# Relation masks moved from VectorE to GpSimd, another PSUM bank for one transpose, and new stage orders in a fused two-layer graph kernel

**Trace summary.** One profiled execution on the slowest core, in us unless ns is written; L12 is line 12 of the kernel. 1 busy time (PEld: TensorE's weight loads), 2 busy tenths in 40 slices (PEclk: granted clock), 3 DMA queues, 4 the chain that ended last, 5 costly groups with the idle time before them and its releaser, 6 DMA issues.

```text
span 3716.5 us, 90602 instructions
## 1 busy us (share of the span) xinstructions
PE 3579.1 (96%) x31744; PEld 2772.1 (75%) x31744; DVE 3300.1 (89%) x7556; ACT 2581.2 (69%) x7043; POOL 833.5 (22%) x778
## 2 busy tenths in 40 slices
PE   5899999999999999999999999999999999999996
PEld 4677777777777777777777777777777777777775
DVE  3899999999999999999999999999999999999984
ACT  4677777677777777777777767776767777777762
POOL 0121221221222222222212212212212222222221
PEclk7999999999999999999999999999999999999998
DMA  3010110110100100101101101101101001011000
GB/s 108 15 35 17 34 34 17 34 34 17 34 28 23 34 19 31 34 17 34 34 17 34 34 17 34 34 17 34 34 17 34 25 26 34 17 34 34 17 29 9
DMA packets 113440, 107.94 MB, mean 29 GB/s; under 512 B 9216, under 2 KB 113152, under 8 KB 113408
## 3 DMA queue, kind: packets, MB, share of 16 engines
q1 hardware_dynamic: 110736, 107.51, 9.1%
q10 hardware_dynamic: 2672, 0.01, 0.0%
HBM read 90.71 MB, written 16.78 MB: 29 GB/s over the span
## 4 chain that ended last, share of the span: by engine, by line
PE 88%; ACT 6%; issue 2%; DVE 2%; POOL 0%; DMA 0%; ACTq 0%; SPq 0%; POOLq 0%; DVEq 0%
PE G L730 24%; PE O L730 20%; PE SC L730 17%; PE T L730 11%; PE T L815 6%; PE S L730 6%; ACT SC L492 5%; PE G L736 2%; PE S L736 1%; DVE A L671 1%; PE T L736 1%; PE SC L736 1%; ACT oT L446 1%; PE SC L916 0%; ACT PT L439 0%
## 5 line engine op out<-in xcount | busy, mean ns | idle before, releaser
L671 DVE TENSOR_TENSOR A<-PT,M 128x2048 f32<-128x2048 f32 x512 | 1154.4, 2286 | 6.3 <-PE O L730 6.2
L347 POOL TENSOR_TENSOR rs_b<-ve_b,minus_half 128x2 f32<-128x2 f32 x128 | 88.9, 695 | 2106.0 <-DVE ve_b L552 2106.0
L431 ACT ACTIVATE P<-P 128x256 f32<-128x256 f32 x1024 | 515.1, 511 | 1.7 <-DVE P L593 0.9
L730 PE MATMUL O<-A,V 128*32 128x256 f32 x8192 | 495.7, 383 | 7.2 <-DVE V L644 4.7
L730 PE MATMUL G<-w_sb,gT 128*128 128x256 f32 x2048 | 483.4, 380 | 0.9 <-ACT gT L528 0.9
L492 ACT ACTIVATE SC<-SC,nb 128x256 f32<-128x256 f32 x1024 | 467.1, 464 | 7.0 <-DVE nb L649 7.0
L585 DVE CUSTOM_DVE_ANT_0 P<-SC,negm 128x256 f32<-128x256 f32 x1024 | 374.4, 420 | 85.6 <-issue 85.6
L730 PEld LDWEIGHTS G<-w_sb,gT 128*128 128x128 f32 x2048 | 370.8, 191 | 41.3 <-ACT gT L528 1.2
L439 ACT COPY PT<-T 128x512 f32<-128x512 f32 x512 | 307.3, 600 | 122.6 <-PE T L815 115.4
L730 PEld LDWEIGHTS O<-A,V 128*32 128x32 f32 x8192 | 241.7, 110 | 189.9 <-issue 46.4
L815 PE MATMUL T<-ident,P 128*128 128x128 f32 x2048 | 323.2, 281 | 61.1 <-ACT PT L439 57.2
(11 more groups left out here) (128 smaller groups left out, 7807.2 us busy)
## 6 DMA issues: line engine op xcount, KB each, us to landing
xT<-in_xT SPq DMA_DIRECT2D x64, 256.0 KB, 4.2
adj_in<-in_adj SPq DMA_DIRECT2D x64, 256.0 KB, 4.5
xTf<-in_xT SPq DMA_DIRECT2D x64, 256.0 KB, 2.8
adjT_in<-in_adjT SPq DMA_DIRECT2D x64, 256.0 KB, 3.0
xb<-in_x SPq DMA_DIRECT2D x64, 256.0 KB, 3.9
out_x<-r SPq DMA_DIRECT2D x64, 256.0 KB, 2.2
A<-in_L_gnn_Wv SPq DMA_DIRECT2D x4, 256.0 KB, 7.5
gT<-in_L_gnn_W SPq DMA_DIRECT2D x1, 1024.0 KB, 8.5
```

Of the source, the lines that this page charges most:

```text
L431: last = nc.scalar.activation(pb[:, 0:N], pb[:, 0:N], ACT.Exp, bias=pb[:, N:N + 1], scale=-1.0, accum_out=sum0[:, t, u:u + 1])
L671: nc.vector.tensor_tensor(A1[:, :, q, :, :], probs, M1[:, :, :, :], ALU.mult).then_inc(A1_ready, 1)
L730: return nc.tensor.matmul(out_, lhsT, rhs, start=start, stop=stop)
```

**Old kernel.**

| | before |
|---|---|
| median of the runs | 3722.26 us (3720.65 to 3726.45) |
| profiled execution, its own time | 3718.32 us |
| its span in the trace | 3716.5 us |
| PE busy | 3579.1 us, 96% |
| PE weight loads busy | 2772.1 us, 75% |
| DVE busy | 3300.1 us, 89% |
| ACT busy | 2581.2 us, 69% |
| POOL busy | 833.5 us, 22% |
| DMA | 107.94 MB, 29 GB/s over the span |

**Task.**

```python
# layer 0, heads H=8, DH=32
q, k, v = heads(x @ Wq), heads(x @ Wk), heads(x @ Wv)
e = einsum('whqd,whkd->whqk', q, k);  e = where(e >= 0, e, 0.2 * e)
attn = softmax(where(adj > 0, e, NEG));  h = einsum('whqk,whkd->whqd', attn, v)
out = layernorm(h, g1, b1);  out = concatenate([out, x]) @ Wffn.T
x1 = layernorm(out, g2, b2) + x
# layer 1, R=4 relations, FF=1024
q, k = x1 @ Wq + bq, x1 @ Wk + bk
attn = softmax(einsum('bhid,bhjd->bhij', q, k) / sqrt(dh))
for r in range(4):
    v_r = x1 @ Wv[r] + bv[r]
    mask = (adj == r)
    out = out + einsum('bhij,bhjd->bhid', attn * mask, v_r)
x2 = ln(x1 + out @ Wo + bo, g1, beta1)
result = ln(x2 + gelu(x2 @ W1 + b1) @ W2 + b2, g2, beta2)
```

**Patch.** Three things are changed. The four comparisons that build the masks of layer 1 go from VectorE's list to GpSimd's, with one tiny operation (`begun`, 128x2) ahead of them. The transposed x1 (stage x1) is written to bank S0 of layer 0 in place of SC[0]; so its wait on the score bank's readers goes, and the stage o0 of the next graph, which writes S0, waits until the copy's readers are done. And the lists of stages of all five engines are new.

```diff
--- before.py
+++ after.py
@@ -68,28 +68,28 @@
 
 ORDER_TEXTS = {
     "PE": """
-T0.3/1 A1.1.0/3 A1.1.1/3 R0.1/1 A1.1.2/3 A1.1.3/3 A0.0/1 Z1/3 v1.0/2 T0.4/1 S1.1/2 T0.5/1 W1/3 T0.6/1 T0.7/1
-v1.1/2 A0.1/1 H1.1/2 o0/1 X1/3 v1.2/2 T1.1/2 v1.3/2 N0/1 F1.0/3 L0.0/1 k0/0 F1.1/3 L0.1/1 q0/0 F1.2/3
-A1.0.0/2 A1.0.1/2 R0.0/0 v0/0 F1.3/3 x1/1 A1.0.2/2 A1.0.3/2 q1/1 k1/1 F2.0/3 S1.0/1 T0.0/0 F2.1/3 T0.1/0
-F2.2/3 H1.0/1 T0.2/0 F2.3/3 T1.0/1
+S1.1/2 T0.5/1 v1.0/2 T0.6/1 W1/3 T0.7/1 v1.1/2 A0.1/1 o0/1 H1.1/2 X1/3 v1.2/2 T1.1/2 v1.3/2 N0/1 F1.0/3 k0/0
+L0.0/1 q0/0 L0.1/1 F1.1/3 R0.0/0 v0/0 A1.0.0/2 A1.0.1/2 A1.0.2/2 A1.0.3/2 x1/1 T0.0/0 F1.2/3 q1/1 k1/1
+F1.3/3 T0.1/0 S1.0/1 F2.0/3 F2.1/3 F2.2/3 H1.0/1 F2.3/3 T1.0/1 A1.1.0/2 A1.1.1/2 T0.2/0 R0.1/0 T0.3/0
+A1.1.2/2 A0.0/0 A1.1.3/2 Z1/2 T0.4/0
 """,
     "DVE": """
-N0/1 x2/3 T1.0/2 T1.1/2 T1.2/2 m0/0 T1.3/2 F0/1 v1.3/2 V1/2 Y0/1 R0.0/0 R0.1/0 S0.0/0 S0.1/0 R0.2/0 R0.3/0
-x1/1 S0.2/0 T1.4/2 S0.3/0 T1.5/2 S1.0/1 S1.1/1 S1.2/1 S1.3/1 H1.0/1 T1.6/2 T1.7/2 m1/1 r2/3 R0.4/0 R0.5/0
-S0.4/0 S0.5/0 R0.6/0 R0.7/0 S0.6/0 S0.7/0 W1/2 Y1/3 S1.4/1 S1.5/1 v1.0/1 r1/2 S1.6/1 S1.7/1 H1.1/1 X1/2
-v1.1/1 O0/0 v1.2/1
+S1.6/2 v1.0/2 S1.7/2 r1/3 v1.1/2 H1.1/2 X1/3 O0/1 v1.2/2 N0/1 x2/3 T1.0/2 T1.1/2 T1.2/2 T1.3/2 m0/0 F0/1
+v1.3/2 R0.0/0 Y0/1 S0.0/0 R0.1/0 R0.2/0 R0.3/0 V1/2 S0.1/0 S0.2/0 x1/1 T1.4/2 T1.5/2 T1.6/2 S1.0/1 S1.1/1
+S1.2/1 S1.3/1 S0.3/0 H1.0/1 T1.7/2 r2/3 R0.4/0 R0.5/0 S0.4/0 S0.5/0 R0.6/0 R0.7/0 S0.6/0 Y1/3 S0.7/0 W1/2
+S1.4/1 S1.5/1
 """,
     "ACT": """
-k1/2 S0.2/1 T0.0/1 S1.0/2 S1.1/2 T0.1/1 S1.2/2 S1.3/2 H1.0/2 S0.3/1 T0.2/1 T1.0/2 T1.1/2 T1.2/2 T1.3/2
-T0.3/1 V1/3 o0.0/1 S0.4/1 S0.5/1 T0.4/1 S0.6/1 T0.5/1 S0.7/1 T0.6/1 S1.4/2 T0.7/1 S1.5/2 S1.6/2 o0.1/1
-H1.1/2 S1.7/2 X1/3 N0/1 F1.0/3 k0/0 F1.1/3 T1.4/2 T1.5/2 T1.6/2 T1.7/2 q0/0 F1.2/3 v0/0 x1/1 F1.3/3 S0.0/0
-S0.1/0 q1/1
+H1.0/2 S0.3/1 T1.0/2 T1.1/2 T1.2/2 T1.3/2 T0.2/1 T0.3/1 S0.4/1 o0.0/1 S0.5/1 T0.4/1 V1/3 S0.6/1 T0.5/1
+S0.7/1 T0.6/1 T0.7/1 S1.4/2 S1.5/2 o0.1/1 S1.6/2 H1.1/2 S1.7/2 X1/3 N0/1 F1.0/3 k0/0 T1.4/2 T1.5/2 T1.6/2
+q0/0 T1.7/2 F1.1/3 v0/0 S0.0/0 x1/1 T0.0/0 S0.1/0 F1.2/3 q1/1 k1/1 F1.3/3 S0.2/0 T0.1/0 S1.0/1 S1.1/1 S1.2/1
+S1.3/1
 """,
     "POOL": """
-F0/1 e0/1 Y0/1 r2/3 Y1/3 b1/1 r1/2 X1/2 O0/0
+Y1/3 b1/1 r1/2 X1/2 O0/0 F0/0 e0/0 Y0/0 m1/0 r2/2
 """,
     "SP": """
-load_xTf/1 load_adjT/1 load_x/1 load_xT/0 load_adj/0 Y1/3
+load_xT/0 load_adj/0 load_xTf/0 load_x/0 load_adjT/1 Y1/3
 """,
 }
 ORDERS = {engine: [(name.split(".")[0], *map(int, name.split(".")[1:]), int(lag))
@@ -131,6 +131,7 @@
                (("L0_gnn_g1", C), ("L0_gnn_b1", C), ("L1_gnn_bq", C), ("L1_gnn_bk", C), ("L1_gnn_b1", FC),
                 ("L1_gnn_g1", C), ("L1_gnn_beta1", C))}
         minus_half = sb("minus_half", [P, T])
+        begun = sb("begun", [P, T])
         held = sb("held", [P, U + 4])
         bqs = sb("bqs", [P, C])
 
@@ -372,6 +373,15 @@
                     pool.wait_ge(x1b_ready, n)
                 nc.gpsimd.tensor_tensor(x1[:, :, :], y0[:, :, :], xb[:, :, :], ALU.add).then_inc(x1_ready, 1)
 
+            def m1(n):
+                pool.wait_ge(adjT_loaded, 16 * (n + 1))
+                if later(n):
+                    pool.wait_ge(A1_ready, n * U)
+                nc.gpsimd.tensor_tensor(begun[:, :], minus_half[:, :], minus_half[:, :], ALU.mult)
+                for r in range(R):
+                    last = nc.gpsimd.tensor_scalar(M1[:, r, :, :], adjT_in[:, :, :], float(r), None, ALU.is_equal)
+                last.then_inc(mask_ready, 1)
+
             def b1(n):
                 pool.wait_ge(x1_ready, n + 1)
                 if later(n):
@@ -401,7 +411,7 @@
                 nc.gpsimd.tensor_tensor(out_tok[:, :, :], r2[:, :, :], vec("L1_gnn_beta2"), ALU.add)\
                     .then_inc(out_ready, 1)
 
-            all_graphs({"e0": e0, "O0": O0_, "F0": F0, "Y0": Y0, "b1": b1, "r1": r1_, "X1": X1, "r2": r2_, "Y1": Y1},
+            all_graphs({"m1": m1, "e0": e0, "O0": O0_, "F0": F0, "Y0": Y0, "b1": b1, "r1": r1_, "X1": X1, "r2": r2_, "Y1": Y1},
                        pool.Fori, ORDERS["POOL"])
 
         @block.scalar
@@ -467,7 +477,7 @@
                     act.wait_ge(wv1_loaded, 16 * R)
                     nc.scalar.copy(wv1h[:, :, :, :], wv1_in).then_inc(w1h_ready, 1)
                 act.wait_ge(xT1_psum, n + 1)
-                nc.scalar.copy(xh1[:, :, :], two(SC[0])).then_inc(xh1_ready, 1)
+                nc.scalar.copy(xh1[:, :, :], two(S0)).then_inc(xh1_ready, 1)
 
             def q1(n):
                 act.wait_ge(q1_psum, n + 1)
@@ -626,15 +636,7 @@
                         .then_inc(w1l_ready, 1)
                     dve.wait_ge(w1l_ready, 1)
                 dve.wait_ge(xh1_ready, n + 1)
-                low(xl1, SC[0], xh1).then_inc(xl1_ready, 1)
-
-            def m1(n):
-                dve.wait_ge(adjT_loaded, 16 * (n + 1))
-                if later(n):
-                    dve.wait_ge(A1_ready, n * U)
-                for r in range(R):
-                    last = nc.vector.tensor_scalar(M1[:, r, :, :], adjT_in[:, :, :], float(r), None, ALU.is_equal)
-                last.then_inc(mask_ready, 1)
+                low(xl1, S0, xh1).then_inc(xl1_ready, 1)
 
             def v1(n, r):
                 dve.wait_ge(v1_psum, n * R + r + 1)
@@ -720,7 +722,7 @@
 
             all_graphs({"m0": m0, "R0": R0, "S0": S0_, "O0": O0_, "N0": N0,
                         "F0": F0,
-                        "Y0": Y0, "x1": x1_, "m1": m1, "v1": v1, "S1": S1_, "H1": H1, "T1": T1_, "V1": V1_,
+                        "Y0": Y0, "x1": x1_, "v1": v1, "S1": S1_, "H1": H1, "T1": T1_, "V1": V1_,
                         "W1": W1, "r1": r1_, "X1": X1, "x2": x2, "r2": r2_, "Y1": Y1}, dve.Fori, ORDERS["DVE"])
 
         @block.tensor
@@ -839,7 +841,7 @@
             def o0(n):
                 pe.wait_ge(oT0_ready, n * C + C)
                 if later(n):
-                    pe.wait_ge(y0_ready, n)
+                    pe.wait_ge(xl1_ready, n)
                 flip(S0, oT0).then_inc(o0_psum, 1)
 
             def N0(n):
@@ -860,10 +862,7 @@
 
             def x1_(n):
                 pe.wait_ge(x1_ready, n + 1)
-                if later(n):
-                    pe.wait_ge(PT1_ready, n * U)
-                pe.wait_ge(max0_ready, next0(n, 1))
-                flip(SC[0], x1).then_inc(xT1_psum, 1)
+                flip(S0, x1).then_inc(xT1_psum, 1)
 
             def split_channels(bank_, wh, wl, xh, xl, at=0):
                 for o in range(2):
```

**Effect.** The edit saved 1.1% of the run time.

The changed kernel takes 3679.72 us (median, 3677.04 to 3680.59) against 3721.45 us for the kernel before in the same comparison: 41.7 us less, a ratio of 0.9887 (95% interval 0.9872 to 0.9901). The forecast was 3688 us, range 3655 to 3732. One execution of a test further down, TensorE alone with the old list, fell in a slower state (3696.34 us at a mean granted clock of 0.964, the other three at 1.000) and is left out.

A forecast was written before the change was run, and what follows sets the result against it. The prediction took TensorE to bound the kernel, with at most its idle 1.0 us a graph, 62 us over some 62 graphs, to gain. Expecting half, about 34 us, it gave 3722 - 34 = 3688 us, range 3655 to 3732.

The forecast's parts named there:

- TensorE bounds the kernel; VectorE and the masks have slack: From 1500 to 1790 us TensorE busy 284.79 of 290, VectorE 265.18; masks' 1.7 us a graph almost wholly off the path.
- A mask costs at most the 1.28 us of a two-input operation on GpSimd: Masks on GpSimd: some 5 us a graph, in its idle 21 us, with only a 0.70 us power just behind.
- TensorE's own work stays: On TensorE: the same matrix products in another order, so only its idle time can be gained.
- The most there is to gain is TensorE's idle 1.0 us a graph, 62 us: TensorE idles about 1.0 us of a graph's 56.5 us; times some 62 graphs, at most 62 us.
- I expect half of it: Of TensorE's idle time, about 34 us expected gone: 3722 - 34 = 3688 us.
- The fill and the drain stay as they are: The fill and the drain of the kernel: no change expected.
- The largest loss is where ScalarE works through exponentials of layer 1 before it copies for layer 0: Chain of waits leaves TensorE for ScalarE between 1504.3 and 1508.6 us; named the largest loss in one place.
- The new lists put the two transposes nearer to their copies: The two layer 0 transposes come nearer to their copies; given with the expected gain of about 34 us.
- The lists might make TensorE wait elsewhere: Other side: new waits, or masks over 10 us on GpSimd; 0.5 us a graph more, 3753 us; slower 0.18.

**Why the prediction was right, and which of its terms were wrong.**

The forecast was 34 us less; 41.7 us less was measured (3721.45 to 3679.72 us, ratio 0.9887, interval 0.9872 to 0.9901).

**The main cause.** The new stage lists take 0.78 us of waiting out of each graph's 56.33 us. With TensorE's waits removed and its products alone on the engine, the old list needs 54.94 us a graph and the new one 55.01; the full kernels need 56.33 and 55.62. So waiting fell from 1.39 to 0.61 us a graph while the products themselves took 0.07 us more. The largest piece is one place: two transposes of layer 0's probabilities stood back to back in TensorE's list, and the second waited until ScalarE had copied the first out of their common bank, 1.75 us in the full kernel where TensorE alone needs 0.79. The new list puts the 1.73 us product with Wo between them, and these 0.96 us are gone. A smaller wait, at the transpose of layer 0's output (its flip), grew from 0.29 to 0.56 us.

**"TensorE bounds the kernel; VectorE and the masks have slack": right.** With the new lists alone, masks still on VectorE and x1 in its old bank, the kernel took 3679.57 us, the same as with all three edits. With the masks alone moved it took 3732.41 us against 3720.58, 0.31% slower (interval 0.20% to 0.41%), although VectorE was busy 49 us less in the 2800 us looked at. The forecast's 1.7 us a graph for the masks on VectorE added up four durations that overlap in the trace; by busy time they were 91.7 / 64 = 1.43 us.

**"A mask costs at most the 1.28 us of a two-input operation on GpSimd": wrong in size.** It took 1.495 us, four of them 5.87 us. The consequence drawn was still right, as the room behind them was large enough: in the changed kernel the only work that queued behind them, a power of 0.72 us for the last normalisation, is done 4.1 us before VectorE needs it.

**"TensorE's own work stays": right, and not what the busy time says.** The trace shows TensorE's busy time 0.31 us a graph lower after the change, which looks like shorter work. TensorE alone shows 0.07 us more. The busy time had held waits: from the transposes of layer 1's shift to the flip of layer 0's output the old kernel spent 0.56 us where TensorE alone spends 0.27, and the trace has only a gap of 0.12 us there, since the drawn end of a matrix product covers the rest. The Trainium skill, Perfetto Trace Analysis, section Identifying the Most-Contended Engine, says of this that matmul busy time is no good measure of how near a kernel is to its limit, because pipelined instructions look smaller in the trace. The trace here agrees that it is no good measure, but it errs to the other side: between 400 and 3200 us TensorE was busy 2755.53 of 2800 us, 98.4%, where 54.94 / 56.33 = 97.5% was its own work. And the difference between the kernels was split wrongly.

**"The most there is to gain is TensorE's idle 1.0 us a graph, 62 us": the mis-sized term.** It was read from busy time. The waiting that was there to be removed was 1.39 us a graph, some 86 us over 62 graphs. **"I expect half of it"** was a guess and not read from a row; 0.78 of 1.39 us, 56%, was had. A half of a ceiling that was too low made 34 us; a half of the right one would have made 43. That the forecast came this near is in part luck, as no row had given the half.

**"The fill and the drain stay as they are": wrong by some 5 us.** The 0.72 us a graph were worth about 43 us, and the span fell by 38.2.

**"The largest loss is where ScalarE works through exponentials of layer 1 before it copies for layer 0": the right stretch, the wrong wait.** The stretch held two waits. The large one, 0.96 us, was for a copy that ScalarE began as soon as the first transpose of the pair was done, with no exponentials ahead of it. The exponentials held up the other copy, for the flip of layer 0's output; that wait was 0.29 us and did not go away.

**"The new lists put the two transposes nearer to their copies": the wrong mechanism.** The large wait did go. But the two transposes were moved apart: other work for TensorE now covers the copy.

**"The lists might make TensorE wait elsewhere": it came about on a small scale.** The wait at the flip of layer 0's output grew by 0.27 us a graph, against 0.96 us gained. Two small edits of TensorE's list show how large it can get. In the old kernel, layer 1's first value product and the product with Wo moved so that the wait between the two back-to-back transposes vanished: the kernel took 3797.06 us, 2.0% slower, with new waits of 0.97 and 1.11 us a graph. In the new kernel, the third feed-forward product (F1.2) and the transpose of x1 moved in TensorE's list alone: 3777.58 us, 1.5% slower than the kernel before and 2.7% slower than the changed one, as the fourth (F1.3) then waited 1.01 us for a gelu that ScalarE had further back in its list. The gain came with all five lists changed together; which of ScalarE's or VectorE's entries had to move for TensorE's to pay was not taken apart.

**What stays open.** The masks with the bank change cost or gave nothing that the times can tell with the new lists (3679.57 us without them, 3679.72 with them). The bank change was not run alone, so that a small gain of one may hide a small loss of the other: in the traces a graph takes 0.05 us more with the masks on GpSimd, both with the old lists (56.38 against 56.33 us) and, bank change included, with the new (55.62 against 55.57). Why moving the masks alone cost 0.3% is only located: a third is steady, most of the rest is in the drain.

**What to carry to other kernels.**

Where the bounding engine looks 98% busy, get its floor by running its instructions alone, with the waits out: here this gave the waiting that a new order could remove (1.39 us a graph), and overturned a split read from busy time. In this pipeline of in-order lists the largest gain was at a pair like "product, copy by another engine, product into the same bank", with another stage put between them. The same move in TensorE's list alone, with the other engines' lists left as they were, brought larger waits elsewhere. Relief of an engine with slack was worth nothing, though it took 49 us off that engine's busy time.

**What the runs showed of the hardware.**

VectorE's copy of the reciprocals over 512 elements (r<-rinv) took 1463 ns on average in the kernel before and 516 ns in the changed one, the same instruction; it took 1468 ns with the masks alone moved and 515 ns with the lists alone, so it is the lists that changed it. In the kernel before it starts 0.10 us into a GpSimd operation with SBUF operands and lasts until 0.29 us after that one's end. VectorE's timeline and then GpSimd's, kernel before:

```profile
1524.58 1.48 DVE L681 COPY r<-rinv 128x512 f32<-128x512 f32 x1
```

```profile
1524.48 1.29 POOL L356 TENSOR_TENSOR xb<-xb,rep_L_gnn_b 128x512 f32<-128x512 f32 x1
```

and in the changed kernel, in the same order:

```profile
1514.15 0.50 DVE L683 COPY r<-rinv 128x512 f32<-128x512 f32 x1
```

```profile
1513.08 1.29 POOL L374 TENSOR_TENSOR x<-h,xb 128x512 f32<-128x512 f32 x1
```

With the new lists it starts only 0.22 us before the end of a GpSimd operation and again ends 0.28 us behind it. In the last graph, with no GpSimd operation under way, it took 427 ns in both kernels. This is where nearly half of VectorE's 131 us went: 93.6 - 33.0 = 60.6 us from the copy, beside 91.7 us from the masks and 12 us from the large products, less 35 us that small operations (ve_a, ve_b) took longer. The Trainium skill, SBUF — State Buffer, "SBUF: two separate sides", states a pair of ports that GpSimd shares with VectorE, when the VectorE operation is in a two-port mode or has two SBUF inputs, under an exclusive lock, so that the later one blocks until the other's instruction ends. The copy's end at 1526.06 us, 0.29 us behind GpSimd's at 1525.77, and the 0.28 us in the changed kernel agree with it; in which mode the copy ran no trace here shows. No run tested what the copy alone is worth to the kernel's time.

The changed lists also cost ScalarE 122 more table loads (187 + 122 + 63 against 126 + 63 + 61 in the three large groups, 1283 ns each), 156 us of busy time, and the kernel was faster all the same, with ScalarE busy 75% of the span. The wait that is left is for ScalarE; whether fewer table loads would shorten it was not run.
